# One-bank maxima at full height, the Hadamard matrix first, the down weight's transform on VectorE, and new orders

**Profile.** How to read it: one execution, slowest core, us unless ns; L and a number is a source line. 1 busy time by engine, 2 the same in 40 slices (tenths; PEclk the granted TensorE clock), 3 DMA queues, 4 the chain that set the end, 5 groups by cost and what they waited for, 6 DMA issues and landing times.

```text
span 192.1 us, 5683 instructions; the slowest of 8 cores (190.0 to 192.1 us)
## 1 busy us (share of the span) xinstructions
PE 168.7 (88%) x2382; PEld 130.3 (68%) x2382; DVE 118.7 (62%) x281; ACT 89.6 (47%) x155; POOL 63.9 (33%) x80
## 2 busy tenths in 40 slices
PE   6829959999999999996897899798897799899994
PEld 4618947768677565656664678677785597677894
DVE  5279984756556957767899999810016336856341
ACT  3046548673465335433893555677652224124320
POOL 7866855231020019995020116990001001201000
PEclk9985978999999999999999999999999999999999
DMA  6980000702000000300292000000000000000001
GB/s 141 268 279 32 0 0 0 212 12 109 0 3 3 0 7 0 113 0 3 73 307 116 3 3 3 3 3 3 3 5 0 3 0 0 0 0 0 3 0 55
DMA packets 6088, 8.50 MB, mean 44 GB/s; under 512 B 432, under 2 KB 5552, under 8 KB 5808
## 3 DMA queue, kind: packets, MB, share of 16 engines
q1 hardware_dynamic: 5104, 7.34, 12.7%
q10 hardware_dynamic: 960, 0.81, 1.3%
HBM read 7.88 MB, written 0.26 MB: 42 GB/s over the span
## 4 chain that ended last, share of the span: by engine, by line
PE 64%; DVE 22%; POOL 5%; ACT 4%; issue 4%; POOLq 0%; DVEq 0%
PE bankU L688 11%; PE bankU L581 9%; DVE mx L906 7%; PE bankM L546 5%; PE bankM L715 4%; PE bankT L608 4%; ACT probs L790 3%; PE bankT L546 3%; PE bankU L517 3%; PE bankM L517 3%; PE bankU L530 2%; PE bankM L530 2%; PE bankT L517 2%; PE bankU L590 2%; PE bankT L704 2%
## 5 line engine op out<-in xcount | busy, mean ns | idle before, releaser
L906 DVE TENSOR_REDUCE mx<-bankM 128x1 f32<-128x512 f32 (+1 forms) x54 | 32.7, 627 | 15.8 <-PE bankM L546 6.3
L790 ACT ACTIVATE probs<-bankU 128x960 f32<-128x960 f32 (+2 forms) x36 | 30.3, 883 | 21.5 <-PE bankU L590 19.5
L688 PE MATMUL bankU<-ug,oxT 128*128 128x512 f32 x96 | 24.4, 399 | 0.5 <-DVE oxT L1002 0.5
L581 PE MATMUL bankU<-qsp,khi 32*128 32x256 f32 (+7 forms) x348 | 22.0, 301 | 1.6 <-ACT probs L790 1.2
L906 DVE TENSOR_REDUCE mx<-bankT 128x1 f32<-128x512 f32 (+1 forms) x26 | 16.8, 645 | 5.9 <-PE bankM L546 2.9
L419 POOL TENSOR_TENSOR lrstd<-lvar,rootexp 128x1 f32<-128x1 f32 x6 | 3.9, 652 | 49.4 <-DVE lvar L978 49.4
L546 PE MATMUL bankM<-khi,qspread 64*128 64x512 f32 (+1 forms) x54 | 18.9, 468 | 1.6 <-DVE mx L906 1.6
L688 PEld LDWEIGHTS bankU<-ug,oxT 128*128 128x128 f32 x96 | 17.2, 188 | 4.2 <-DVE oxT L1002 0.7
L406 POOL TENSOR_TENSOR fly<-fly 128x1024 f32<-128x1024 f32 x6 | 14.2, 2371 | 17.4 <-DVE fly L930 17.3
L608 PE MATMUL bankT<-probs,v_aug 128*17 128x128 f32 (+7 forms) x768 | 19.2, 243 | 0.0
L581 PEld LDWEIGHTS bankU<-qsp,khi 32*128 32x128 f32 x348 | 15.1, 184 | 5.9 <-ACT probs L790 3.9
(11 more groups left out here) (192 smaller groups left out, 348.7 us busy)
## 6 DMA issues: line engine op xcount, KB each, us to landing
xin<-x SPq DMA_DIRECT2D x4, 512.0 KB, 10.6
ug_raw<-w_ugT SPq DMA_DIRECT2D x2, 1024.0 KB, 9.6
dn_raw<-w_dnT SPq DMA_DIRECT2D x1, 1024.0 KB, 7.0
gate_row<-gate_rows SPq DMA_DIRECT2D x1, 512.0 KB, 3.5
resid<-x_own SPq DMA_DIRECT2D x1, 256.0 KB, 3.5
w_raw<-w_q ACTq DMA_DIRECT2D x1, 256.0 KB, 3.9
w_raw<-w_k ACTq DMA_DIRECT2D x1, 256.0 KB, 9.5
w_raw<-w_v ACTq DMA_DIRECT2D x1, 256.0 KB, 10.2
```

The costliest lines, as they stand in the source:

```text
L581: nc.tensor.matmul(bank(o, r)[:, at:at + RH * nq], (khi, klo)[a][rows, g, keys_of], qsp[c][rows, g, :, q0:P * t + P], start=(step == 0), s ...
L688: last = nc.tensor.matmul(bankU[:, 2 * (use % 2) + which, :], own(b, t)[:, k, :], ug[a][:, k, at:at + CH], start=(i == 0), stop=(i == len( ...
L790: nc.scalar.activation(probs[:, n % PROB_SLOTS, 2 * p:2 * p + 2, 0:width], score_pair(n, p)[:, :, 0:width], ACT.Exp, scale=DH ** -0.5).the ...
L906: nc.vector.reduce_max(mx[g][:, r, i, piece:piece + 1], bank(o, r)[:, 0:dict(pieces_of(i))[k0]], AX.X).then_inc(sem("max"), 1)
```

**Timings so far.**

| | before |
|---|---|
| median of 3 runs | 195.42 us (195.2 to 195.99) |
| the profiled execution's own time | 194.01 us |
| its span, slowest core | 192.1 us |
| busy: PE, DVE, ACT, POOL | 168.7, 118.7, 89.6, 63.9 us |
| chain that ended last: PE, DVE, POOL, ACT | 64%, 22%, 5%, 4% |

**Task.**

```python
x = x + attn_a(layernorm(x), w_q, w_k, w_v, w_o)   # x: (1, 2048, 256), 16 heads of 16, causal softmax
x = x + ffn(layernorm(x), ...)
x = x + attn_b(layernorm(x), weight_qkv, weight_out)   # sequence length 1 as called: folds to one matrix
x = x + ffn(layernorm(x), ...)

def ffn(input, ...):
    x = fwht(x * SU_ug) / SCALE                     # Walsh-Hadamard transform over 256
    x_up = x @ W_up.T * (Wscale_ug[:INTER] * SCALE)
    x_gate = x @ W_gate.T * (Wscale_ug[INTER:] * SCALE)
    x = silu(x_gate) * x_up
    x = fwht(x * SU_dp) / SCALE                     # over 1024; the kernel applies it to W_down once
    return x @ W_down.T * (Wscale_dp * SCALE)
```

**Modification.**

- A maxima step covers 16 query positions of 8 heads over 128 x (i+1) keys, in one bank, by one product of 128 contraction rows. Before it covered 32 positions of 8 heads in two halves: two products of 64 contraction rows each, into two banks, over 256 x (i+1) keys. The causal mask is one product per masked piece, 128 columns wide. There are 8 combines and T steps instead of 4, and 8 spreads instead of 4.
- The Hadamard matrix's levels are built before VectorE's other work.
- The "fly" levels move from GpSimd to VectorE, the down weight's high parts from ScalarE to VectorE, the fold's low part from GpSimd to VectorE. The buffers of the transform now lie over the spread queries, so the levels wait for the last maxima step.
- A wait that an engine has already made is left out.
- GpSimd builds fewer and smaller masks, behind the identity.
- All four orders are new: the transform steps "hd" go from before S5 to behind S8, and the output product of tile 0 from before S9 to behind V15.

```diff
-PE = [..., (("hd", 3), ("M1",)), (("hd", 1), ("M0",)),
-    (("S", 4), ...), (("M", 0, 4, 512), ("T1", "M1")), (("hd", 0), ("M0",)), (("hd", 2), ("T1",)),
+PE = [..., (("V", 7), ("T0",)), (("hd", 0), ("M0",)), (("M", 1, 13, 512), ("M1",)), (("M", 1, 14, 512), ("T1",)), (("V", 8), ("T0",)),
...
+    (("S", 12), ...), (("V", 11), ("T0",)), (("S", 13), ...), (("hd", 1), ("T1",)), (("V", 12), ("T0",)),
...
-DVE = [("stat", 0), ("stat", 1), ("gains",), ("places",), ("low", 0, 0), ("low", 0, 1), ("stat", 2), ("hadamard",), ("q_low", 1), ("stat", 3),
-    ("q_low", 0), ("low", 1, 0), ("low", 1, 1), ("stat", 4), ...
+DVE = [("stat", 0), ("stat", 1), ("gains",), ("places",), ("low", 0, 0), ("low", 0, 1), ("stat", 2), ("stat", 3), ("low", 1, 0), ("low", 1, 1),
+    ("stat", 4), ("q_low", 0), ("q_low", 1), ...
+    ..., ("fly_copy", 2), ("fly", 0, 1),
+    ("fly", 0, 0), ("add", 0, 0), ("pair", 0, 0), ("norm_own", 0, 0), ("fly", 1, 1), ("fly", 1, 0), ("fly", 2, 0), ("fly", 2, 1), ("dn_high", 0),
...
-                    for r in range(HALVES):
-                        rows = slice(P // 2 * r, P // 2 * r + P // 2)
-                        last = nc.tensor.matmul(bank(o, r)[:, 0:nk], qspread[rows, g, i, :], khi[rows, g, k0:k0 + nk], start=True, stop=not masked)
+                    last = nc.tensor.matmul(bank(o)[:, 0:nk], qspread[:, g, i, :], khi[:, g, k0:k0 + nk], start=True, stop=not masked)
                     if masked:
-                        for r in range(HALVES):
-                            rows = slice(P // 2 * r, P // 2 * r + MQ)
-                            last = nc.tensor.matmul(bank(o, r)[:, nk - SEEN:nk], chosen[rows, :], causal[r][rows, :], start=False, stop=True)
+                        last = nc.tensor.matmul(bank(o)[:, nk - P:nk], identb[:], causal[:], start=False, stop=True)
...
+                def fly_level(level, half):
+                    if level:
+                        dve.wait_ge(sem("fly"), 2 * level)
+                    else:
+                        wait_for(dve, max((("fly_copy", n) for n in range(KF // 2)), key=lambda o: RANK[o]))
+                        dve.wait_ge(sem("M"), MAXIMA)
+                    a = fly[level % 2][:].rearrange("p (a two h) n -> p a two (h n)", two=2, h=2 ** level)
+                    b = fly[1 - level % 2][:].rearrange("p (a two h) n -> p a two (h n)", two=2, h=2 ** level)
+                    nc.vector.tensor_tensor(b[:, :, half, :], a[:, :, 0, :], a[:, :, 1, :], (ALU.add, ALU.subtract)[half]).then_inc(sem("fly"), 1)
+
+                def high_down(f):
+                    dve.wait_ge(sem("fly"), 6)
+                    dve.wait_ge(sem("scales"), 1)
+                    nc.vector.tensor_scalar(dn[0][:, f, :], fly[1][:, f, :], down_gain[:, f:f + 1], None, ALU.mult).then_inc(sem("dn_high"), 1)
...
+                hadamard_levels()
                 nc.vector.memset(mparts[:], 0.0).then_inc(sem("mparts_set"), 1)
```

More of the change, by code:

```diff
@@ L40 @@
 RH = GH // R
[L41 to L45, removed]
+MC = 4
 VW = DH + 1
@@ L77, in pieces_of @@
 def pieces_of(i):
-    return [(k0, min(CH, SEEN * (i + 1) - k0)) for k0 in range(0, SEEN * (i + 1), CH)]
+    return [(k0, min(CH, P * (i + 1) - k0)) for k0 in range(0, P * (i + 1), CH)]
 TRANSFORMED = (0, 2)
@@ new lines @@
+ACTS = [("w_high", 0), ("norm", 0), ("high", 0, 1), ("high", 0, 0), ("w_high", 1), ("w_high", 2), ("norm", 1), ("split_q", 0), ("high", 1, 0),
+    ("high", 1, 1), ("norm", 2), ("split_q", 1), ("split_k", 0, 0), ("norm", 3), ("high", 2, 0), ("keep_v", 0, 1), ("high", 3, 0), ("high", 3, 1),
+    ("high", 2, 1), ("norm", 4), ("keep_v", 0, 0), ("split_k", 0, 1), ("keep_v", 2, 0), ("keep_v", 1, 0), ("split_k", 1, 0), ("keep_v", 1, 1),
+    ("split_k", 1, 1), ("rows", 1, 0), ("rows", 0, 1), ("rows", 0, 0), ("exp", 0, 0), ("exp", 0, 1), ("split_k", 2, 0), ("high", 4, 0),
+    ("exp", 1, 0), ("exp", 1, 1), ("exp", 2, 0), ("exp", 2, 1), ("rows", 1, 1), ("read", 0, 0), ("high", 4, 1), ("exp", 3, 0), ("exp", 3, 1),
+    ("split_k", 3, 0), ("split_k", 3, 1), ("rows", 0, 2), ("exp", 4, 0), ("exp", 4, 1), ("keep_v", 3, 0), ("rows", 0, 3), ("exp", 5, 0),
+    ("exp", 5, 1), ("split_k", 2, 1), ("exp", 6, 0), ("exp", 6, 1), ("read", 1, 0), ("o_high", 1, 0), ("exp", 7, 0), ("exp", 7, 1), ("keep_v", 2, 1),
+    ("o_high", 0, 0), ("exp", 8, 0), ("exp", 8, 1), ("keep_v", 3, 1), ("wo_high",), ("exp", 9, 0), ("exp", 9, 1), ("ab_high",), ("exp", 10, 0),
+    ("exp", 10, 1), ("rows", 1, 3), ("exp", 11, 0), ("exp", 11, 1), ("rows", 1, 2), ("exp", 12, 0), ("exp", 12, 1), ("exp", 13, 0), ("exp", 13, 1),
+    ("read", 0, 1), ("exp", 14, 0), ("exp", 14, 1), ("o_high", 0, 1), ("exp", 15, 0), ("exp", 15, 1), ("exp", 16, 0), ("exp", 16, 1), ("exp", 17, 0),
+    ("exp", 17, 1), ("exp", 18, 0), ("copy", 0, 0), ("exp", 18, 1), ("exp", 19, 0), ("high_own", 0, 0), ("exp", 19, 1), ("silu_first",),
+    ("read", 1, 1), ("o_high", 1, 1), ("silu", 0, 0, 0), ("silu", 0, 0, 1), ("copy", 0, 1), ("high_own", 0, 1), ("mid_high", 0, 0, 0),
+    ("mid_high", 0, 0, 1), ("silu", 0, 1, 0), ("silu", 0, 1, 1), ("high_own", 1, 0), ("mid_high", 0, 1, 0), ("mid_high", 0, 1, 1), ("copy", 2, 0),
+    ("high_own", 2, 0), ("high_own", 1, 1), ("silu", 1, 0, 0), ("silu", 1, 0, 1), ("mid_high", 1, 0, 0), ("copy", 2, 1), ("mid_high", 1, 0, 1),
+    ("high_own", 2, 1), ("silu", 1, 1, 0), ("silu", 1, 1, 1), ("mid_high", 1, 1, 0), ("mid_high", 1, 1, 1)]
@@ L182 @@
 PE_AT = {o: n for n, (o, _) in enumerate(PE) if o[0] != "warm"}
+MAXIMA = sum(1 for o in RANK if o[0] == "M")
 USE_OF = {o[1:]: RANK[o] - 1 for o in RANK if o[0] == "gate"}
@@ L197, in reader @@
         return ("add", 0, o[1])
-    return ({"turn": "low", "q": "split_q", "k": "split_k", "v": "keep_v", "T": "rows", "R": "divide", "O": "o_low", "hd": "fly_copy",
-             "fold": "ab_high", "turn_own": "low_own", "mid": "mid_low"}[kind],) + rest
+    return ({"M": "max", "turn": "low", "q": "split_q", "k": "split_k", "v": "keep_v", "T": "rows", "R": "divide", "O": "o_low", "hd": "fly_copy",
+             "fold": "ab_low", "turn_own": "low_own", "mid": "mid_low"}[kind],) + rest
 def before_in(bank, o):
@@ L208 @@
 SMALL = {}
-for _name, _n in (("sud", KF), ("up_gain", KF), ("head_of_row", HH), ("parity", RH), ("place", QB), ("real", 1)):
+for _name, _n in (("sud", KF), ("up_gain", KF), ("head_of_row", GH), ("parity", RH), ("place", QB), ("real", 1)):
     SMALL[_name] = (sum(n for _, n in SMALL.values()), _n)
@@ L238, in build @@
         ident, identb = sb("ident", [P, P]), sb("identb", [P, P], bf16)
-        chosen = sb("chosen", [P, P], bf16)
-        causal = [sb(f"causal{r}", [P, SEEN], bf16) for r in range(HALVES)]
+        causal = sb("causal", [P, P], bf16)
         had, had_tmp = sb("had", [P, P]), sb("had_tmp", [P, P])
@@ L250, in build @@
         lstats, lmv, lvar, lrstd = sb("lstats", [P, 3, OT, 6]), sb("lmv", [P, 3, OT, 2]), sb("lvar", [P, 3, OT]), sb("lrstd", [P, 3, OT])
-        mx = [sb(f"mx{g}", [P, HALVES, MBLOCKS, NCH]) for g in range(G)]
-        mtop = sb("mtop", [P, G, HALVES, MBLOCKS])
-        mparts = sb("mparts", [P, G, HALVES, P // 2 + P * MBLOCKS], bf16)
+        mx = [sb(f"mx{g}", [P, TILES, NCH]) for g in range(G)]
+        mtop = sb("mtop", [P, G, TILES])
+        mparts = sb("mparts", [P, G, TILES, P], bf16)
         rec = sb("rec", [P, G, OT, GH])
-        mrow = sb("mrow", [P, G, HH, OWN], bf16)
+        mrow = sb("mrow", [P, G, GH, OWN], bf16)
         arena("keys", 2 * size([P, G, S]))
@@ L262, in build @@
         qsp = [sb(f"qsp{i}", [P, G, RH, OWN], fp32r) for i in range(2)]
-        qspread = sb("qspread", [P, G, MBLOCKS, P], fp32r)
+        arena("spread", size([P, G, TILES, P]))
+        qspread = over("spread", "qspread", [P, G, TILES, P], fp32r)
+        fly = [over("spread", f"fly{i}", [P, KF, D], fp32, i * size([P, KF, D])) for i in range(2)]
+        dn = [over("spread", f"dn{i}", [P, KF, D], fp32r, i * size([P, KF, D])) for i in range(2)]
         q32 = sb("q32", [P, G, OWN])
@@ L284, in build @@
         o_all = sb("o_all", [P, OT, D])
-        arena("fly", 2 * size([P, KF, D]))
-        fly = [over("fly", f"fly{i}", [P, KF, D], fp32, i * size([P, KF, D])) for i in range(2)]
-        dn = [over("fly", f"dn{i}", [P, KF, D], fp32r, i * size([P, KF, D])) for i in range(2)]
         dn_raw = over("xin", "dn_raw", [P, KF, D])
@@ L293, in build @@
         ab = [over("wqkv", f"ab{i}", [P, KD, D], fp32r, (2 + i) * size([P, KD, D])) for i in range(2)]
-        ab_whole = over("wqkv", "ab_whole", [P, KD, D], fp32, 3 * size([P, KD, D]))
         bankT = ctx.enter_context(nc.psum_tensor("bankT", [P, 2, CH], fp32))
@@ L332, in whole, with news @@
             return k32[:, SPLITS.index(u) % 2, :]
+        waited = {}
+        def news(engine, name, value):
+            known = waited.get((id(engine), name), 0)
+            waited[id(engine), name] = max(known, value)
+            return known < value
         def wait_for(engine, o):
-            engine.wait_ge(sem(o[0]), RANK[o])
```

(167 more changed lines are left out.)

119 lines of the change are left out of this document (42 added, 77 removed), and 82 rows, old and new, of the table PE.

**Predicted.** VectorE was taken to bound the start, and a nearly full TensorE from 33 us on, except VectorE in 97 to 112 us. 195.4 - 4 - 4 + 4.5 + 0.5 = 192.4, with new orders 191.5 us; range 187.5 to 196.5.

**After the run.** New time over old: 0.9691, so faster.

The kernel takes 188.81 us (188.68 to 189.03), against 195.46 us in the same comparison: a ratio of 0.9691 (0.9653 to 0.9729), 6.0 us less by the ratio and 6.65 us by the medians (of four executions each). The profiled execution's own time is 188.68 us, its span 186.5 us on the slowest core; the span before was 192.1 us. The prediction was 191.5 us, range 187.5 to 196.5.

What follows compares the result with a forecast made beforehand.

Steps and rivals of the forecast that it cites:

- the Hadamard matrix's levels: At the start: moved to the first microseconds, where VectorE waits for x, their 4.3 us leave the chain; counted -4 us.
- The full-height product: TensorE's maxima: 80 full-height products instead of 40 half-height pairs, some 22 us instead of 16; +4 to +5 us.
- the term of 4 us for freed banks: Full stretch from 33 us: VectorE loses down-weight work, maxima need one bank, transforms fill TensorE's gaps; together -4 us.
- 0.9 us more for the orders: All engines' new orders may give somewhat more, taking the sum of 192.4 us to 191.5 us.
- The transform on VectorE: In 121 to 150 us: six levels and eight high parts, an estimated 11 us, fit VectorE's idle time; +0.5 us.
- its fear: Behind the maxima: VectorE's late transform work holds up the first down product; part of the way to a slower kernel.
- The slow case of 199 us: Products mostly expose weight loads (80 x 0.43 = 34 us, +17, half hidden), first down product late; slower by over 0.5%: 0.15.

**Why the prediction was right, and one term was mis-sized.**

The main cause of the gain is the front. The prediction said that the Hadamard matrix's levels, 4.3 us of VectorE's work between a chunk's statistics and the query splits, would leave the chain and bring 4 us. The kernel took 188.81 us where it had taken 195.46 us. The first key product starts 5.1 us earlier in the median core (26.4 to 21.3 us), and with nothing but the levels moved first and the orders up to the first key product laid out as in the new kernel, the old kernel took 0.9747 of its time (0.9686 to 0.9807), 4.9 us of the 6.0 us that the whole change brings by its ratio. The place was right, the reason only in part: with the levels alone moved first the time fell by 2.3 us (1.4 to 3.1) and the first key product came 1.2 us earlier, as both query splits (2.54 and 1.58 us on the chain) still stood ahead of the low parts of x. The rest of the front's gain came with the new orders: x's low parts went ahead of the query splits on VectorE, x's normalisation ahead of the query copies on ScalarE, and the weights' splits and the warm products moved too. These were not tried apart. The prediction read the levels' 4.3 us off the chain as if nothing else would take their place. That the front still gave more than its 4 us is luck as far as this term goes: the orders around the levels made up for it.

The full-height product was judged rightly. The prediction said that 80 full-height products cost TensorE 4 to 5 us more than 40 half-height pairs, some 22 us instead of 16 (its own 40 x 0.43 would have been 17). From start to start, without idle time, they held TensorE for 22.5 us in the new kernel, where the pairs held it for 16.6 us. But the prediction took this cost of the products for a cost of the middle, the stretch from the first key product to the last V. With the front's orders new and all others as before, one bank each lengthened the middle by only 2.3 us where the granted clock was 1.00 (113.2 to 115.5 us), as the full-height products of keys, values and turns around the maxima took 2.0 us less. The time grew by about 4.6 us (3 to 6); the half of it that the middle at full clock doesn't show stays open. In the new kernel a 512-column maxima product takes 0.43 us on the chain right behind score or value products and 0.23 to 0.29 us behind others, while a pair took 0.43 us for two banks. The Trainium skill says in "TensorE: Matmul & The Clock Gate", section "The mechanism", that products in distinct row groups run side by side, about 4 ns apart. The trace before agrees: the two products of the pair at 80.30 us start 3 to 4 ns apart, and each lasts 0.50 us.

The step that was mis-sized is the term of 4 us for freed banks, an emptier VectorE and transform steps behind the maxima, which was said to cancel against the products' 4.5 us, with up to 0.9 us more for the orders. Against a kernel with the same front and the same one-bank products, but the old orders and the old transform behind it, the new one is 6.8 us shorter in the middle where the clock was 1.00 (115.5 to 108.7 us; 6.6 us by the medians of all cores). So against the kernel before, the middle gains 3.8 us net at that clock, and 2.3 us by the medians, instead of nothing. It is idle time that went: on a core at full clock, from the first maxima product to the last V, TensorE was busy for 101.2 of 109.7 us before and for 102.2 of 105.5 us after. In the old orders the freed banks gave little: with one bank each TensorE still waited 3.0 us for reduces to free a bank (3.3 us with two). The waits for combines, exponentials and rows of the maxima, 6.3 us there, are all but gone in the new orders. How the 6.8 us divide between the orders and the transform's new place stays open. One bank for each product is no gain by itself: in the old orders it took back nearly all of the front's gain (ratio 0.9981 to the kernel before, 0.9936 to 1.0027).

The transform on VectorE was sized well, and its fear did not come true. Its instructions in the new trace (engine, operation, count, then duration in ns min/median/max, first and last start):

```profile
L919 DVE TENSOR_SCALAR dn<-fly,down_gain x8: 344/348/356, 132.5 to 142.7; 128x256 fp32r<-128x256 f32 x8
L965 DVE SCALAR_TENSOR_TENSOR dn<-fly,down_gain,dn x8: 476/480/483, 133.0 to 143.4; 128x256 fp32r<-128x256 f32 x8
L914 DVE TENSOR_TENSOR fly<-fly x6: 1216/1218/1225, 122.8 to 131.2; 128x1024 f32<-128x1024 f32 x6
```

Six levels of 1.22 us and eight high parts of 0.35 us are 10.1 us; 11 were forecast. The last low part starts at 143.4 us and the first down product at 146.2 us, and no wait of it for the transform shows. The stretch behind the last V is as long as before (51.4 and 51.6 us). On GpSimd each level took 2.37 us. The Trainium skill, "GPSIMD Engine Reference", section "Elementwise — side-by-side cycle accounting", has an add of two tensors 1.96 times slower on GpSimd than on VectorE at 2048 elements; here it is 2.37 / 1.22 = 1.94 at 1024, so the trace agrees.

Leaving out waits that were already made did nothing: with all of them made again the ratio was 0.9635 (0.9567 to 0.9702), against 0.9691 (0.9653 to 0.9729).

The slow case of 199 us (0.43 us for each of the 80 products, first down product late) did not happen: the products hold TensorE for 0.28 us each. In the new order 71 of them stand in twos to fours, but in the old orders all did, so that is not what the new orders add. The 2.7 us between the forecast 191.5 us and the measured 188.81 us are the mis-sized term of the middle and about 1 us that the front brought beyond its 4.

**What to carry to other kernels.**

An item on the chain is worth its length only until the next thing that waits beside it: list what stands behind it on every engine, and reorder that too. Here moving the levels gave 2.3 us and moving them with the order around them 4.9 us. Judge a tile's new shape together with an order laid out for it: the shape alone in the old order cost about 4.6 us and would have been thrown away, and the whole gained. Then try the new order with the old shape too; here that was not done, so the shape itself may still be a loss. Where one of two full engines is idle in the next stretch, work may move there: 10 us of it showed no cost at their new place here. And compare a stretch between kernels only where its granted clock is the same: one middle grew by 3.6 us in the medians and by 2.3 us at clock 1.00.

**What was not expected of the hardware.**

After the front was shortened, its chain ran through TensorE's own products of zeros: 46 of them in 5.8 us of the chain, the last 22 in 2.40 us right ahead of the first key product. What they may be worth shows in the kernel before: there TensorE was idle for about 2.1 us ahead of that product, the granted clock of core 6 was 0.60 (a mix of 1.2 and 2.4 GHz) in the 2 us behind it, and its six products took 2.88 us, against 1.39 us with the front laid out anew and no such gap. Whether fewer of them would do was not tried.

The cores differ more after the change: spans from 179.5 us at a clock of 1.000 to 186.5 us at 0.973, where before they were 190.0 to 192.1 us. The start of the first key product alone spreads from 19.4 to 23.5 us after, and from 26.1 to 26.7 us before. The chain now begins at x's load and no longer at GpSimd's masks and low weights: the first chunk of x lands at 7.9 to 10.1 us, and on seven of the eight cores the first key product follows 11.5 to 12.0 us behind it. The slowest core gains 5.6 us of span and the median core 8.2 us (191.6 to 183.4 us).
